# Attention in a macaron block: stacked q and k turned by transposing DMA transfers instead of TensorE

## Chip, cores and metric

One core of one Trainium2 chip. The metric is device time in microseconds of one execution of the program, inputs in HBM to output in HBM.

## What is computed

Eight sequences of 512 tokens, width 128, go through half an expert layer, an attention layer and half an expert layer again. The attention is what matters here:

```
q, k, v = heads of layernorm(x) @ Wq, Wk, Wv      # 8 q heads, 4 kv heads, 16 wide
q, k = rope(q), rope(k)
scores = q @ k.T * 0.25 + head_scales * (q[:3] . dirs) * (k[:3] . dirs)
allowed = (j <= i) & ((j < 4) | (j >= i - 127))   # a window of 128 and 4 sink tokens
out = softmax(where(allowed, scores, -inf)) @ v
x = x + out.reshape(...) @ Wo
```

The expert layer sends each token to one of 16 experts (top 1, limited capacity), in float32.

## The kernel before, in words

The program has four stages in a row: routing of all tokens, the experts, attention, the experts once more. Attention runs batch by batch; a batch (one sequence) is four tiles of 128 tokens, so there are 32 tiles. The routing of the second expert layer is woven into attention two batches behind.

Every engine has its own program, written out for all batches by `for b in range(-3, B + 2): step(b)`. Engines meet only at semaphores. In step (b, t), with k = 4b + t, PE works on several tiles at once: scores of tile k + 1, turned scores of tile k, values of tile k - 1, output of tile k - 2, and the turn of q and k of tile k + 2.

Scores need float32 accuracy from bfloat16 products, so q and k are split into bfloat16 parts and stacked: each head of q and k becomes 96 columns (KR, six parts of 16). DVE writes the stacks `qs` and `ks` for one batch in two halves (`stack`, L1238 to L1253). Each stack has tokens on partitions; the products need the 96 columns on partitions, so they must be turned:

- PE turns the eight q heads of a tile into bank 4 (`turn_q`, L683 to L688), after the stack is ready and bank 4 is free.
- ACT copies the bank into rows 0 to 95 of `qT` (L967).
- PE turns the four k heads into bank 4 (`turn_k`, L690 to L694) once q is copied, and ACT copies them into `kT` (L988).

`scores` (L696, matmuls on L707) waits for the copy of k and computes scores with queries on partitions. DVE takes the masked maximum of each head (`maxima`, L1197), the sinks' too (`sink_scores`, L712), splits its negative into three bfloat16 parts (L1213 to L1216), PE turns these (`turn_max`, L743) and ACT copies them into rows 96 to 107 of `qT` (L1005). Rows 96 to 107 of `kT` hold ones and zeros, loaded from a table at the start (L468). So `turned_scores` (L733, L736), with 108 rows, gives scores with keys on partitions and the maximum already taken off. ACT takes the exponential (L975, L978), PE multiplies with the values (L768, L776), turns the sums (L784), turns the output (L790) and projects it (L795), and DVE adds it to x (L1258). Bank 4 is shared by `turn_q`, `turn_k`, `turn_out` and the routing's turn; a `Bank` object makes each wait for the copy out of the one before.

SP issues the plain transfers. Ahead of attention it reloads x batch by batch (L515), then fills the second slots buffer with eight transfers (L517), and then writes out one batch after another as its adds are done (L518 to L521):

```
for a in range(PAIRS):
    sp.dma_start(slots_p[1][a], fresh[:]).then_inc(fresh_out[1], 16)
for b in range(B):
    sp.wait_ge(x_added, TB * (b + 1))
    sp.dma_start(out_b[b], xall[:, TB * b:TB * (b + 1), :]).then_inc(out_written, 16)
```

POOL clears constants at the very start (L1335 to L1338), takes reciprocal roots for the norms (L1342), scatters tokens to slots (L1352), rotates q and k (L432 to L435) and copies v (L1397).

Of the kernel before, what the change touches and what calls it, by code (L numbers as in the profile page):

```python
# [17 lines left out]
BF16 = mybir.dt.bfloat16  # L18
# [5 lines left out]
P = 128  # L24
# [27 lines left out]
def constants():  # L52
# [43 lines left out]
    for k, c in cols16.items():  # L96
        ath[k] = (o, o + c)
        o += c
    rows = np.zeros((MR, KV, T), np.float32)
    for r in range(MR):  # L100
        rows[r, r // 3] = 1.0
    bf16 = mybir.dt.np(BF16)
    return (np.concatenate(list(tabs.values()), 1), at, np.concatenate(list(tabs16.values()), 1).astype(bf16), ath,
            rows.astype(bf16))

# [44 lines left out]

def macaron(nc, x, Wq, Wk, Wv, Wo, head_scales, head_dirs, gate_w, w1, w2, out):
    cf, at, ch, ath, kr_ones = constants()
    cf_d = nc.inline_tensor(cf, "tables")
    ch_d = nc.inline_tensor(ch, "tables16")
    ones_d = nc.inline_tensor(kr_ones, "max_rows")
    cf_d, ch_d, ones_d = (a.ap() if hasattr(a, "ap") and callable(a.ap) else a for a in (cf_d, ch_d, ones_d))

# [11 lines left out]
    with ctx:  # L169
        def sb(name, shape, dt=F32):  # L170
            return ctx.enter_context(nc.sbuf_tensor(name, shape, dt))
# [81 lines left out]
        rest = sb("rest", [P, TB, H + KV, HD])  # L253
        qs = sb("qs", [P, TB, H, KR], BF16)
        ks = sb("ks", [P, TB, KV, KR], BF16)
        qT = sb("qT", [KR + MR, KV, G, TB, P], BF16)
        kT = sb("kT", [KR + MR, KV, TB, P], BF16)
        mx = sb("mx", [P, H])
# [19 lines left out]
        yps = [b6[:, 0:CAP], b7[:, 0:CAP]]  # L278
        b4h = b4[:, :].bitcast(BF16)
        b6h = b6[:, :].bitcast(BF16)  # L280
# [61 lines left out]

        q_turned = sem("q_turned")
        q_copied = sem("q_copied")
        k_turned = sem("k_turned")
        k_copied = sem("k_copied")
        v_copied = sem("v_copied")
# [20 lines left out]

        N_WEIGHTS = 7
        ST = TB - 1  # L370
# [70 lines left out]
        def _(sp):  # L441
# [25 lines left out]
            sp.dma_start(hs4[:, :], head_scales.unsqueeze(0).to_broadcast([P, H])).then_inc(weights_in, 16)  # L467
            sp.dma_start(kT[KR:KR + MR].rearrange("r k t p -> r k (t p)"), ones_d).then_inc(weights_in, 16)  # L468
            sp.dma_start(x1_d, x_rows).then_inc(x_copied, 16)
# [46 lines left out]
            for a in range(PAIRS):  # L516
                sp.dma_start(slots_p[1][a], fresh[:]).then_inc(fresh_out[1], 16)  # L517
            for b in range(B):  # L518

                sp.wait_ge(x_added, TB * (b + 1))  # L520
                sp.dma_start(out_b[b], xall[:, TB * b:TB * (b + 1), :]).then_inc(out_written, 16)  # L521
            experts(1)
# [5 lines left out]
        def _(pe):  # L528
# [153 lines left out]

            def turn_q(n, t, bb, b, d):  # L683
                pe.wait_ge(a_stacked, bb * 2 + (t // 2 + 1))
                bank4.take(pe, b, q_copied, lambda b: b * TB + d + 1)
                for h in range(H):
                    last = turn(b4h[0:KR, P * h:P * (h + 1)], qs[:, t, h, :], identb)  # L687
                last.then_inc(q_turned, 1)  # L688

            def turn_k(n, t, b, d):  # L690
                bank4.take(pe, b, k_copied, lambda b: b * TB + d + 1)
                for j in range(KV):
                    last = turn(b4h[0:KR, P * j:P * (j + 1)], ks[:, t, j, :], identb)
                last.then_inc(k_turned, 1)  # L694

            def scores(n, t):  # L696

                pe.wait_ge(k_copied, n + 1)
                lo = 0 if t else P
                for h in range(2):  # L700

                    wait(pe, st_exp, n * 2 + h - 3)
                    for jj in range(2):
                        j = 2 * h + jj
                        bank = sc[h][:, jj, :].rearrange("p (g k) -> p g k", g=G)
                        for g in range(G):
                            last = mm(bank[:, g, lo:2 * P], qT[0:KR, j, g, t, :],  # L707
                                      kT[0:KR, j, t - 1:t + 1, :] if t else kT[0:KR, j, t, :],
                                      start=(g == 0), stop=(g == G - 1), skip_group_check=True)
                    last.then_inc(s_ready, 1)  # L710

            def sink_scores(t, b):  # L712

                bank7.take(pe, b, ps_diff, lambda b: b * ST + t)
                cols = b7[:, 0:H * SINKS].rearrange("p (h s) -> p h s", s=SINKS)
                if t == 1:
                    mm(cols, identb, tab16["sink1"].unsqueeze(1).to_broadcast([P, H, SINKS]), start=True, stop=False, skip_group_check=True)
                for h in range(H):
                    last = mm(cols[:, h, :], qT[0:KR, h // G, h % G, t, :], kT[0:KR, h // G, 0, 0:SINKS],
                              start=(t > 1 and h == 0), stop=(h == H - 1), skip_group_check=True)  # L720
                last.then_inc(sink_ready, 1)

            def turned_scores(n, t, h, more):
# [5 lines left out]
                for jj in range(2):  # L729
# [5 lines left out]
                    for kb in range(lo, 2):  # L735
                        last = mm(bank[:, kb], kT[:, j, t - 1 + kb, :], qT[:, j, :, t, :], start=False, stop=(kb == 1), skip_group_check=True)  # L736
                last.then_inc(st_ready, 1)
# [59 lines left out]
            def step(b):  # L797
                for t in range(TB):
# [10 lines left out]
                    if has(e, TILES) and te:  # L809
                        turn_sinks(te, be, b)  # L810
                    if has(d, TILES):
                        turn_q(d, td, bd, b, t + 2)
                    if has(f, TILES):
# [3 lines left out]
                    if has(e, TILES):  # L817
                        values(e, te, 0, be)
                    if has(d, TILES):
                        turn_k(d, td, b, t + 2)  # L820
                    if has(k, TILES):
# [38 lines left out]
        def _(act):  # L860
# [89 lines left out]
            def step(b):  # L950
                for t in range(TB):
# [8 lines left out]
                    if has(e, TILES) and te:  # L960
# [3 lines left out]
                        nc.scalar.copy(pskT[:, :], b6[0:H * SINKS, 0:P]).then_inc(ps_copied, 1)  # L964
                    if has(d, TILES):
                        act.wait_ge(q_turned, d + 1)
                        nc.scalar.copy(qT[0:KR, :, :, td, :].rearrange("r k g q -> r (k g) q"),  # L967
                                       b4h[0:KR, :].rearrange("r (h q) -> r h q", h=H)).then_inc(q_copied, 1)
                    for h in range(2):
# [13 lines left out]
                        if h == 0 and t == 3 and has(b - 1, B):  # L983
                            r_norm_wait(b - 1 + B)
                            normalise((b - 1) * TB, xn, rstd[0], nbias, r_xn, (0, 1))
                        if h == 0 and has(d, TILES):
                            act.wait_ge(k_turned, d + 1)
                            nc.scalar.copy(kT[0:KR, :, td, :], b4h[0:KR, 0:KV * P].rearrange("r (k q) -> r k q", k=KV)).then_inc(k_copied, 1)  # L988
                    if has(f, TILES):
# [43 lines left out]
        def _(dve):  # L1033
# [200 lines left out]

            q5 = qs[:].rearrange("p t h (s d) -> p t h s d", s=NP)
            k5 = ks[:].rearrange("p t h (s d) -> p t h s d", s=NP)

            def stack(bb, half):  # L1238
# [4 lines left out]

                wait(dve, k_turned, (bb - 1) * TB + 2 * half + 2)
                two = slice(2 * half, 2 * half + 2)
# [80 lines left out]
        def _(pool):  # L1326
# [10 lines left out]
            link(gp.memset(nhalf[:], -0.5))  # L1337
            gp.memset(vaug[:, :, :, HD:2 * HD], 1.0)  # L1338

            def rstds(g, ve, r, var, done):  # L1340
# [106 lines left out]
```

## Time and profile before

| | |
|---|---|
| median of 3 runs | 605.74 us (605.1 to 607.04) |
| profiled execution | 606.0 us, its span 604.2 us |
| routing, experts | 0 to about 70 us, about 70 to 168 us |
| attention with the second routing | about 168 to 504 us |
| experts again | about 504 to 604 us |
| mean granted TensorE clock | 0.932 of full speed |

How to read it: the span goes from the first to the last instruction. "Busy" adds up the times in which an engine works. The chain that ended last is followed back from the end: at each step to what released the instruction, or to the one before it on its engine. Only work on that chain sets the time. In groups of instructions, the numbers after the count are busy us and mean ns of one, then the idle time just before them and what ended it.

### The profile page before, as it was taken

The page shows a single profiled execution, that of the slowest core. Times are in us where ns is not written, and L with a number is a line of the kernel's source. Part 1 is how long each engine was busy: PE and PEld are TensorE (multiplying, and loading weights), DVE is VectorE, ACT ScalarE, POOL GpSimd, SP SyncE. Part 2 cuts the span into 40 slices and gives each one's busy share as a digit, 9 for nine tenths or more (in the row PEclk, how much of TensorE's full clock was granted, in tenths as well). Part 3 has the DMA queues.
Part 4 walks back from the last instruction along what each step waited for, and adds up shares of the span by engine and source line. Part 5 has one row for each costly group of instructions (what it writes and reads, how often), then busy time and mean ns, then how long its engine had stood idle before and what let it go on. Part 6 is the DMA issues. An engine that isn't in the chain of part 4 may idle for free.

```text
span 604.2 us, 11001 instructions
## 1 busy us (share of the span) xinstructions
PE 481.9 (80%) x3080; PEld 316.9 (52%) x3083; DVE 346.8 (57%) x1826; ACT 315.0 (52%) x624; POOL 221.5 (37%) x266
## 2 busy tenths in 40 slices
PE   4444399999455789999998999998999936999991
PEld 3333166666223556565565655556565523766660
DVE  4654223332229778969979797988957142333320
ACT  5333153434234477676777768676776431443430
POOL 2767203535634050410515244061212232053555
PEclk9999999999877699989999999999999756999996
DMA  8831235454336000000000000000001012455440
GB/s 285 252 116 50 64 103 161 149 166 124 122 90 230 4 2 1 19 1 2 19 10 23 11 23 11 10 29 10 28 7 32 16 33 63 145 152 160 141 123 29
DMA packets 44697, 45.59 MB, mean 75 GB/s; under 512 B 4919, under 2 KB 34000, under 8 KB 44616
## 3 DMA queue, kind: packets, MB, share of 16 engines
q1 hardware_dynamic: 40040, 36.79, 20.0%
q0 software_dynamic: 4608, 8.22, 4.0%
q8 instruction: 22, 0.36, 0.3%
q14 instruction: 27, 0.22, 0.1%
HBM read 29.27 MB, written 19.17 MB: 80 GB/s over the span
## 4 chain that ended last, share of the span: by engine, by line
PE 45%; DVE 27%; issue 11%; ACT 5%; POOL 5%; DMA 4%; SPq 1%; POOLq 0%; DVEq 0%; ACTq 0%
PE sc L599 11%; DVE junk L1197 11%; PE b L609 7%; PE b L588 4%; PE b L768 4%; PE sc L707 3%; POOL slots L1352 2%; DMA slots<-pay,slot_i 2%; PE b L555 2%; PE b L623 2%; PE b L679 2%; POOL x L1372 2%; ACT qT L1005 2%; PE b L776 1%; ACT xn L866 1%
## 5 line engine op out<-in xcount | busy, mean ns | idle before, releaser
L1197 DVE CUSTOM_DVE_ANT_0 junk<-sc,cht 128x256 bf16<-128x256 f32 (+1 forms) x256 | 82.2, 387 | 9.0 <-PE sc L707 7.4
L911 ACT ACTIVATE hT<-sc 128x320 f32<-128x320 f32 x128 | 56.0, 437 | 53.4 <-PE sc L599 33.8
L1352 POOL DMA_INDIRECT slots<-pay,slot_i x64 | 63.5, 992 | 53.4 <-DVE slot_i L1115 25.9
L599 PE MATMUL sc<-enT,w1s 128*128 128x320 f32 x256 | 74.9, 436 | 0.5 <-DVE enT L1160 0.2
L609 PE MATMUL b<-hT,w2s 128*128 128x320 f32 x256 | 73.8, 433 | 0.0
L1397 POOL COPY vaug<-vall 128x64 f32<-128x64 f32 x32 | 8.4, 266 | 176.5 <-PE b L776 113.4
L768 PE MATMUL b<-probs,vaug 128*32 128x256 f32 x448 | 62.6, 395 | 0.0
L1372 POOL DMA_INDIRECT out<-yrow,ytok x40 | 38.9, 973 | 58.9 <-DVE yrow L1170 48.3
L1372 POOL DMA_INDIRECT x<-yrow,ytok x40 | 38.9, 972 | 58.7 <-DVE yrow L1170 46.9
L599 PEld LDWEIGHTS sc<-enT,w1s 128*128 128x128 f32 x256 | 47.5, 190 | 21.2 <-issue 3.1
L975 ACT ACTIVATE probs<-sc 128x1024 f32<-128x1024 f32 x48 | 49.1, 1022 | 17.9 <-PE sc L736 17.7
L609 PEld LDWEIGHTS b<-hT,w2s 128*128 128x128 f32 x256 | 47.4, 190 | 17.7
L1152 DVE TENSOR_SCALAR en<-rows 128x128 f32<-128x128 f32 (+1 forms) x80 | 22.6, 368 | 53.0 <-DMA rows<-slots 50.5
L918 ACT COPY yT<-b 128x320 f32<-128x320 f32 x32 | 13.6, 425 | 68.0 <-PE b L609 37.1
L733 PE MATMUL sc<-cht 128*128 128x512 bf16 (+1 forms) x128 | 45.1, 358 | 2.9 <-DVE mx L1197 2.3
L736 PE MATMUL sc<-qT,kT 108*128 108x256 bf16 x224 | 45.0, 274 | 0.0
L967 ACT COPY qT<-b 96x1024 bf16<-96x1024 bf16 x32 | 32.2, 1006 | 18.5 <-PE b L687 18.5
L1170 DVE SCALAR_TENSOR_TENSOR yrow<-b,rows 128x128 f32<-128x128 f32 x80 | 22.2, 344 | 33.5 <-PE b L623 33.5
L536 PE MATMUL sc<-cht 128*128 128x512 bf16 x39 | 14.8, 529 | 31.1 <-DMA slots<-pay,slot_i 18.7
L1159 DVE COPY enT<-b 128x512 f32<-128x512 f32 x16 | 11.1, 692 | 46.7 <-PE b L588 46.7
L866 ACT ACTIVATE xn<-xall,nbias,rstd 128x128 f32<-128x128 f32 x64 | 27.1, 485 | 19.2 <-DVE nbias L1066 17.8
L1005 ACT COPY qT<-b 12x1024 bf16<-12x1024 bf16 x32 | 32.1, 1004 | 1.7 <-PE b L743 1.0
(146 smaller groups left out, 963.1 us busy)
## 6 DMA issues: line engine op xcount, KB each, us to landing
w1s<-in_L_ffn_w SPq DMA_DIRECT2D x32, 256.0 KB
w2s<-in_L_ffn_w SPq DMA_DIRECT2D x32, 256.0 KB
slots<-fresh SPq DMA_DIRECT2D x16, 330.0 KB, 4.5
rows<-slots SPq DMA_DIRECT2D x16, 330.0 KB
xall<-in_L_attn_x SPq DMA_DIRECT2D x8, 256.0 KB
xall<-x SPq DMA_DIRECT2D x8, 256.0 KB, 2.7
out<-xall SPq DMA_DIRECT2D x8, 256.0 KB
slots<-pay,slot_i POOLq DMA_INDIRECT x64
```

What stands on the lines that cost most here:

```text
L599: mm(hid[f], w1s[a][:, P * f:P * (f + 1)], enT[:, :, HALF * a:HALF * (a + 1)], start=True, stop=True).then_inc(e_hid, 1)
L609: last = mm(yps[a], w2s[a][:, f, :], hT[a][:, f, :], start=(f == 0), stop=(f == FC - 1))
L733: mm(bank[:, lo:], identb, tab16["turned_window"].rearrange("p (b q) -> p b q", b=2)[:, lo:].unsqueeze(2).to_broadcast([P, 2 - lo, G, P]), ...
L736: last = mm(bank[:, kb], kT[:, j, t - 1 + kb, :], qT[:, j, :, t, :], start=False, stop=(kb == 1), skip_group_check=True)
L768: last = mm(b5[2 * HD * j:2 * HD * (j + 1), 0:G * P], vaug[:, t - 1 + kb, j, :], probs[t % 2][:, j, kb].rearrange("p g q -> p (g q)"), sta ...
L866: nc.scalar.activation(dst[:, t, :], tiles(n0 + t, 1).rearrange("p a d -> p (a d)"), ACT.Identity, scale=r[:, t:t + 1], bias=nb[:, t:t + 1 ...
L911: nc.scalar.activation(hT[a][:, f, :], hid[f], ACT.Gelu_apprx_tanh).then_inc(e_gelu, 1)
L975: nc.scalar.activation(probs[t % 2][:, 2 * h:2 * h + 2].rearrange("p j b g q -> p j (b g q)"), sc[h][:], ACT.Exp).then_inc(st_exp, 1)
L1005: nc.scalar.copy(qT[KR:KR + MR, :, :, tc, :].rearrange("r k g q -> r g k q"), b6h[KR:KR + MR, 0:G * P].rearrange("r (g q) -> r g q", g=G). ...
L1197: ins = v.tensor_tensor_reduce(junk[:, H // 2 * h + i, lo:], sc[h][:, i // G, 2 * P * (i % G) + lo:2 * P * (i % G + 1)], tab16["window"][: ...
L1352: gp.indirect_dma_start(out=slots_d[phase], out_offset=bass.IndirectOffsetOnAxis(ap=slot_i[s][:, t:t + 1], axis=0), in_=pay[s][:, t, :], i ...
L1372: gp.indirect_dma_start(out=to, out_offset=bass.IndirectOffsetOnAxis(ap=ytok[u][:, c:c + 1], axis=0), in_=yrow[u][:, c, :], in_offset=None ...
```

## The change

The stacks are padded to 128 columns a head. For each tile SP issues two transposing transfers, from `qs` to `qT` and from `ks` to `kT`, inside SBUF. `turn_q`, `turn_k` and both copies on ACT go. PE keeps the order of the rest, and the banks keep their places. New waits: SP waits for the stack, for the transfer of the same kind before, and for the turned scores that read the place in `qT` or `kT` before; `scores` waits for both transfers of its tile; `stack` waits for the transfers that read the stack before. The writing of out moves into SP's loop. Because all 128 rows of `kT` are now written by the transfer, the ones come from the padding of `ks`, which POOL sets at the start, and the table and its load go. The four sink keys of a batch are copied on ACT into a tile `kS` of their own.

```
-        qs = sb("qs", [P, TB, H, KR], BF16)
-        ks = sb("ks", [P, TB, KV, KR], BF16)
-        qT = sb("qT", [KR + MR, KV, G, TB, P], BF16)
-        kT = sb("kT", [KR + MR, KV, TB, P], BF16)
+        qs = sb("qs", [P, TB, H, P], BF16)
+        ks = sb("ks", [P, TB, KV, P], BF16)
+        qT = sb("qT", [P, KV, G, TB, P], BF16)
+        kT = sb("kT", [P, KV, TB, P], BF16)
+        kS = sb("kS", [KR, KV, SINKS], BF16)
...
-        N_WEIGHTS = 7
+        N_WEIGHTS = 6
...
-            sp.dma_start(kT[KR:KR + MR].rearrange("r k t p -> r k (t p)"), ones_d).then_inc(weights_in, 16)
...
             for a in range(PAIRS):
                 sp.dma_start(slots_p[1][a], fresh[:]).then_inc(fresh_out[1], 16)
-            for b in range(B):
-                sp.wait_ge(x_added, TB * (b + 1))
-                sp.dma_start(out_b[b], xall[:, TB * b:TB * (b + 1), :]).then_inc(out_written, 16)
+            sp.wait_ge(padded, 2)
+            def step(b):
+                for t in range(TB):
+                    d = b * TB + t + 2
+                    bd, td = b + (t + 2) // TB, (t + 2) % TB
+                    if has(d, TILES):
+                        wait_apart(sp, a_stacked, bd * 2 + (td // 2 + 1))
+                        if td == 0:
+                            wait_apart(sp, k_sink, bd)
+                        if not isinstance(d, int) or d:
+                            wait_apart(sp, q_in, d * 16)
+                        wait_apart(sp, st_ready, (d - 3) * 2)
+                        sp.dma_start_transpose(qT[:, :, :, td, :].rearrange("r k g q -> r (k g) q"), qs[:, td].rearrange("p h c -> p (h c)")).then_inc(q_in, 16)
+                        wait_apart(sp, k_in, d * 16)
+                        wait_apart(sp, st_ready, (d - 2) * 2)
+                        sp.dma_start_transpose(kT[:, :, td, :], ks[:, td].rearrange("p h c -> p (h c)")).then_inc(k_in, 16)
+                    if t == 3 and has(b - 1, B):
+                        sp.wait_ge(x_added, b * TB)
+                        sp.dma_start(out_b[bass.ds(b - 1, 1)].rearrange("b p t d -> (b p) t d"), tiles((b - 1) * TB, TB)).then_inc(out_written, 16)
+            for b in range(-3, B + 2):
+                step(b)
...
             def scores(n, t):
-                pe.wait_ge(k_copied, n + 1)
+                wait_apart(pe, q_in, n * 16 + 16)
+                wait_apart(pe, k_in, n * 16 + 16)
...
             def sink_scores(t, b):
+                if t == 1:
+                    pe.wait_ge(k_sink, b + 1)
...
-                    last = mm(cols[:, h, :], qT[0:KR, h // G, h % G, t, :], kT[0:KR, h // G, 0, 0:SINKS],
+                    last = mm(cols[:, h, :], qT[0:KR, h // G, h % G, t, :], kS[:, h // G, :],
...
-                    if has(d, TILES):
-                        turn_q(d, td, bd, b, t + 2)
...
-                    if has(d, TILES):
-                        turn_k(d, td, b, t + 2)
...
-                    if has(d, TILES):
-                        act.wait_ge(q_turned, d + 1)
-                        nc.scalar.copy(qT[0:KR, :, :, td, :].rearrange("r k g q -> r (k g) q"),
-                                       b4h[0:KR, :].rearrange("r (h q) -> r h q", h=H)).then_inc(q_copied, 1)
...
-                        if h == 0 and has(d, TILES):
-                            act.wait_ge(k_turned, d + 1)
-                            nc.scalar.copy(kT[0:KR, :, td, :], b4h[0:KR, 0:KV * P].rearrange("r (k q) -> r k q", k=KV)).then_inc(k_copied, 1)
+                        if h == 0 and t == 3 and has(b + 1, B):
+                            wait_apart(act, k_in, (b + 1) * (16 * TB) + 16)
+                            wait_apart(act, sink_ready, (b + 1) * ST)
+                            nc.scalar.copy(kS[:], kT[0:KR, :, 0, 0:SINKS]).then_inc(k_sink, 1)
...
-                wait(dve, k_turned, (bb - 1) * TB + 2 * half + 2)
+                wait_apart(dve, q_in, (bb - 1) * (16 * TB) + (2 * half + 2) * 16)
+                wait_apart(dve, k_in, (bb - 1) * (16 * TB) + (2 * half + 2) * 16)
...
             gp.memset(vaug[:, :, :, HD:2 * HD], 1.0)
+            gp.memset(qs[:].rearrange("p t h c -> p (t h c)"), 0.0).then_inc(padded, 1)
+            link(gp.memset(ks[:].rearrange("p t h c -> p (t h c)"), 0.0))
+            for j in range(KV):
+                ins = gp.memset(ks[:, :, j, KR + 3 * j:KR + 3 * j + 3], 1.0)
+            ins.then_inc(padded, 1)
```

## Rows read from the trace of the kernel before

**Rows 1.** The page's first part: busy us, share of the span, instructions.

```profile
PE 481.9 (80%) x3080; PEld 316.9 (52%) x3083; DVE 346.8 (57%) x1826; ACT 315.0 (52%) x624; POOL 221.5 (37%) x266
```

**Rows 2.** The chain that ended last, 200 to 470 us, shares by line.

```profile
by line: DVE junk L1197 23.1%; issue 7.9%; PE b L768 6.3%; PE sc L707 5.0%; PE b L679 3.2%; ACT qT L1005 3.0%; PE b L776 2.6%; DVE nrest L1214 2.6%; PE sc L733 2.5%; ACT xn L866 2.4%; DVE nm L1213 2.3%; PE sc L736 2.1%; PE b L795 2.0%; PE b
```

**Rows 3.** Stretches: from:to, length, each engine's busy us, PE clock, DMA share, GB/s.

```profile
189.00:191.00 2.00, 0.66 (x4) 0.45 (x4) 1.99 (x12) 1.25 (x2) 1.74 (x2) 0.50 1.04 388
...
195.00:197.00 2.00, 0.38 (x2) 0.10 (x2) 1.07 (x4) 1.02 (x2) 1.92 (x4) 0.50 0.75 277
197.00:199.00 2.00, 1.38 (x7) 1.19 (x8) 1.79 (x7) 0.80 (x2) 0.48 (x3) 0.50 0.00 1
...
280.00:320.00 40.00, 36.82 (x321) 23.30 (x318) 35.24 (x196) 30.01 (x56) 11.42 (x16) 1.00 0.04 11
```

**Rows 4.** The chain: start us, us, what; scores of the first and last tile.

```profile
191.16 0.62 PE sc L707 x4
...
459.19 0.88 PE sc L707 x8
```

**Rows 5.** Groups of instructions of the whole execution: the turns, their copies, a small copy.

```profile
L967 ACT COPY qT<-b 96x1024 bf16<-96x1024 bf16 x32 | 32.2, 1006 | 18.5 <-PE b L687 18.5
...
L687 PE MATMUL b<-cht,qs 128*96 128x128 bf16 x256 | 21.7, 233 | 2.1 <-DVE ks L1252 2.1
...
L988 ACT COPY kT<-b 96x512 bf16<-96x512 bf16 x32 | 18.3, 573 | 7.7 <-PE b L693 7.7
...
L693 PE MATMUL b<-cht,ks 128*96 128x128 bf16 x128 | 14.0, 234 | 2.9 <-ACT qT L967 2.9
...
L964 ACT COPY pskT<-b 32x128 f32<-32x128 f32 x24 | 6.1, 253 | 6.7 <-PE b L749 6.6
```

**Rows 6.** The chain, 200 to 234 us: first and last of seven turning pieces.

```profile
200.66 0.94 PE b L687 x8
...
229.62 0.35 PE b L693 x4
```

**Rows 7.** The chain, 234 to 460 us: first and last of ten such pieces.

```profile
261.67 0.85 PE b L687 x8
...
440.02 0.48 ACT kT L988
```

**Rows 8.** PE in order of time: last turned scores of a step, scores two steps later.

```profile
274.15 0.27 PE L736 MATMUL sc<-qT,kT 108*128 108x256 bf16 x1
...
287.75 1.04 PE L707 MATMUL sc<-kT,qT 96*128 96x256 bf16 x8
```

**Rows 9.** The page's DMA issues: KB each, median us to landing.

```profile
xall<-x SPq DMA_DIRECT2D x8, 256.0 KB, 2.7
```

**Rows 10.** The page's DMA queues: packets, MB, share of 16 engines.

```profile
q1 hardware_dynamic: 40040, 36.79, 20.0%
```

**Rows 11.** SP's queue in order of time: the fills.

```profile
187.39 6.83 SPq L517 DMA_DIRECT2D slots<-fresh  x8
```

**Rows 12.** The chain: shares from 187 to 198 us; a settled cast.

```profile
by line: DVE junk L1197 15.5%; ACT qT L967 9.2%; ACT qT L1005 9.2%; DVE nm L1213 8.6%; PE b L687 8.3%; PE b L693 6.1%; PE sc L707 5.6%; ACT kT L988 5.4%; DVE nm L1215 4.9%; DVE nrest L1214 4.5%; PE b L672 4.3%; issue 4.0%; PE b L743 3.6%; D
...
246.49 0.20 DVE nm L1213
```

**Rows 13.** All engines in order of time at the start; in brackets idle time before.

```profile
0.74 0.64 POOL L1335 MEMSET fresh<- 128x655 f32 x1 [0.29 <-POOLq L1437]
...
1.52 0.31 POOL L1338 MEMSET vaug<- 128x256 f32 x1
...
5.31 1.04 POOL L1342 TENSOR_TENSOR rstd<-veps,nhalf 128x4 f32<-128x4 f32 x1 [3.48 <-DVE veps L1062]
...
14.52 0.17 DVE L1115 TENSOR_SCALAR slot_i<-slot 128x4 int32<-128x4 f32 x1
...
16.61 1.17 POOL L1352 DMA_INDIRECT slots<-pay,slot_i  x1 [5.59 <-DMA slots<-fresh]
```

More of the change, by code:

```diff
@@ L98, in constants @@
         o += c
-    rows = np.zeros((MR, KV, T), np.float32)
-    for r in range(MR):
-        rows[r, r // 3] = 1.0
     bf16 = mybir.dt.np(BF16)
     return (np.concatenate(list(tabs.values()), 1), at, np.concatenate(list(tabs16.values()), 1).astype(bf16), ath,
-            rows.astype(bf16))
+            )
 class Count:
@@ L151, in macaron @@
 def macaron(nc, x, Wq, Wk, Wv, Wo, head_scales, head_dirs, gate_w, w1, w2, out):
-    cf, at, ch, ath, kr_ones = constants()
+    cf, at, ch, ath = constants()
     cf_d = nc.inline_tensor(cf, "tables")
     ch_d = nc.inline_tensor(ch, "tables16")
-    ones_d = nc.inline_tensor(kr_ones, "max_rows")
-    cf_d, ch_d, ones_d = (a.ap() if hasattr(a, "ap") and callable(a.ap) else a for a in (cf_d, ch_d, ones_d))
+    cf_d, ch_d = (a.ap() if hasattr(a, "ap") and callable(a.ap) else a for a in (cf_d, ch_d))
     slots_d = [nc.dram_tensor(f"slots{i}", (E * CAP, ROW), F32, kind="Internal").ap() for i in range(2)]
@@ L278, in macaron @@
         yps = [b6[:, 0:CAP], b7[:, 0:CAP]]
-        b4h = b4[:, :].bitcast(BF16)
         b6h = b6[:, :].bitcast(BF16)
@@ L341, in macaron @@
         a_vsink = sem("a_vsink")
[L343 to L346, printed above, removed]
+        padded = sem("padded")
+        q_in = sem("q_in")
+        k_in = sem("k_in")
+        k_sink = sem("k_sink")
         v_copied = sem("v_copied")
@@ L681, in a_project @@
                 last.then_inc(a_qkv, 1)
[L683 to L694, printed above, removed]
             def scores(n, t):
-                pe.wait_ge(k_copied, n + 1)
+                wait_apart(pe, q_in, n * 16 + 16)
+                wait_apart(pe, k_in, n * 16 + 16)
                 lo = 0 if t else P
@@ L735, in turned_scores @@
                     for kb in range(lo, 2):
-                        last = mm(bank[:, kb], kT[:, j, t - 1 + kb, :], qT[:, j, :, t, :], start=False, stop=(kb == 1), skip_group_check=True)
+                        last = mm(bank[:, kb], kT[0:KR + MR, j, t - 1 + kb, :], qT[0:KR + MR, j, :, t, :], start=False, stop=(kb == 1), skip_group_check=True)
                 last.then_inc(st_ready, 1)
@@ L1233, in bend @@
                 v.tensor_tensor(rest[:], roped[:], part1[:], ALU.subtract).then_inc(a_bent, 1)
-            q5 = qs[:].rearrange("p t h (s d) -> p t h s d", s=NP)
-            k5 = ks[:].rearrange("p t h (s d) -> p t h s d", s=NP)
+            q5 = qs[:, :, :, 0:KR].rearrange("p t h (s d) -> p t h s d", s=NP)
+            k5 = ks[:, :, :, 0:KR].rearrange("p t h (s d) -> p t h s d", s=NP)
             def stack(bb, half):
```

## The prediction

> **What bounds the kernel now.** I read the page's busy shares first, then the chain that ended last, then the attention stage by stretches. PE is busy for 80% of the span and DVE for 57% [rows 1], which looks like a TensorE kernel; the change sits in attention, though, and there the chain says otherwise. From 200 to 470 us the largest single entry is DVE's masked maximum on L1197 with 23.1%; the turn of q on L687 and its copy on L967 are not among the first [rows 2]. In a settled stretch (280 to 320) PE is busy 36.8 of 40 us and DVE 35.2 [rows 3]: they are almost equally loaded and hand work to each other once per tile. Scores of the first tile start at 191.16 and those of the last at 459.19 [rows 4], so a tile costs (459.19 - 191.16) / 31 = 8.65 us. The reader should keep two things apart: what is taken off an engine, and what of it lay on the chain.
>
> **What the change takes off.** Per tile PE loses eight turns of q and four of k, ACT loses the two copies out of bank 4. By the lines, that is 21.7 + 14.0 us of PE and 32.2 + 18.3 us of ACT [rows 5]: 1.1 us and 1.6 us of each 8.65 us tile. If attention were bound by either engine alone, that would be 36 to 50 us. But only pieces on the chain count. Between 200 and 234 us seven pieces of L687, L693, L967 and L988 stand in it, 0.94 + 1.01 + 0.58 + 0.93 + 0.35 + 0.45 + 0.35 = 4.6 us [rows 6]; from 234 to 460 only ten, together 3.7 us [rows 7]. In the other steps DVE goes from one tile's maxima straight through its routing, means and stacking to the next tile's maxima, and PE and ACT were waiting anyway.
>
> *Steady part (234 to 460).* At most 3.7 us goes. ACT gets a new copy, kS, once per batch; the nearest row is the copy of a 32x128 bank at 253 ns [rows 5], so eight cost 2.0 us. It stands just where the copy of kT stood in the fourth step of a batch, the step in which ACT's run (normalising, exp, oT) is the chain, so in most of those pieces 0.25 takes the place of 0.5. I take a gain of 2.2 us; ends: a gain of 3.7, a loss of 2.0 (no relief, every kS copy on the chain).
>
> *Does the new wait bite there?* SP sends k of tile n+3 when the turned scores of tile n are finished, and right behind it q of tile n+4. The turned scores that end at 274.42 release the k that the scores at 287.75 need [rows 8]: 13.3 us of cover, and q has a step more. A pair of transfers may therefore take up to 8.65 us without anybody waiting. What would be queued behind a late one: on SP the next pair and the writing of out; on PE everything, since scores come first in a step; on DVE the stacking of the next batch, which waits for the transfers that read the old stack. The writes of out move in between the pairs; each waits for an add a step or more in the past, the last one for the last add as before. The load of the ones rows (L468) goes, long before anything needs it. All three cost nothing.
>
> *What a pair costs.* No row shows a transposing transfer. A pair is 256 KB of q and 128 KB of k. Cheap end: a plain transfer of 256 KB of the same queue lands 2.7 us after its issue [rows 9], and the engines move 388 GB/s when full [rows 3], so 384 KB flow in 1.0 us, with about 2.0 us of fixed time. Dear end of the plain kind: the natural piece is one head's row of 128 columns in bfloat16, 256 B, 1,536 pieces for a pair; the SP queue's packets took 20.0% of 16 engines' 604.2 us for 40,040 packets, 48 ns each [rows 10], and 1,536 / 16 x 48 ns = 4.6 us. Those packets are longer (919 B on average), so this leans high for the bytes, low for any work of turning. I take 4.6 us: under 8.65, so nothing in the steady part. The Trainium skill ("Advanced Engine Details and Errata", X-Bar Transpose) says that transposing transfers are as fast as ordinary ones on this chip. By that the cheap end would hold and the sum below would come out 3.6 us lower; no run here shows it yet.
>
> *The start of attention.* Here there is no cover. Before, PE turns q and k of tile 0 as soon as they are stacked, and scores start at 191.16 [rows 4]. The transfers stand on SP behind the eight fills of the second slots buffer, whose issue runs from 187.39 for 6.83 us [rows 11]; SP is free at 194.22. Nor is the queue: the DMA engines are full from 189 on, at 0.75 from 195 to 197, and idle from 197 [rows 3], so the fills flow until about 196.5. The first pair then lands at 196.5 + 1.0 = 197.5 at best, at 196.5 + 4.6 + 2.0 = 203.1 if the fixed time comes on top, and at 196.5 + 4.6 = 201.1 if that overlaps the fills, which I take. Scores of tile 0 are late by 201.1 - 191.2 = **9.9 us** (6.3 to 11.9). DVE is in order and stands at the maxima of tile 0, PE stands at its scores, so the whole pipeline moves; nothing at its end waits for anything but attention.
>
> *The first steps (191 to 234).* Some comes back. In the first step DVE splits the maximum (L1213 to L1215) beside POOL's rotation of q and k: 8.6 + 4.5 + 4.9% of the 11 us from 187 to 198, 2.0 us, where a settled one of the three takes 0.2 [rows 12]. Ten microseconds later POOL is done: some 1.3 us saved. Of the 4.6 us of turning on the chain I count 1.5: around 204 DVE's split of the maximum is ready within 0.3 us of the copies that go, so it is next late; around 210 to 215 PE alone leads. PE's clock is at 0.50, the lower of its levels, from 189 to 199 [rows 3], after a pause; the pause now is longer, the steps then are as slow, so I cost it at nothing. Sum -2.8 (ends 0 and -5.9).
>
> *The start of the kernel.* POOL clears the padded stacks, 4,096 and 2,048 elements a partition. 655 elements took 0.64 us and 256 took 0.31 [rows 13]: 0.83 ns each, 5.5 us with four small ones. POOL had 3.48 us idle there, so the first reciprocal root comes 2.0 us later. The first scatter waited 5.59 us for the fills while its slots were ready at 14.69 against its start at 16.61 [rows 13]: 1.9 us of cover. Cost 0; without it 2.0.
>
> **The sum.** Profiled execution 606.0 us (604.2 us of span and 1.8 around; the median is 605.74): 606.0 + 9.9 - 2.8 - 2.2 + 0 = **610.9**, slower by 0.8%. The ends added: 606.0 + 6.3 - 5.9 - 3.7 = 602.7 and 606.0 + 11.9 + 2.0 + 2.0 = 621.9.
>
> **The rivals.** *A, faster: PE's and ACT's relief is worth more than the chain says.* Place: the steps in which DVE waits for PE's scores. DVE is idle 4.8 of 40 us there [rows 3], 27 us from 234 to 460; if the turns held up a third to a half of that, 9 to 13 us go instead of 2.2 and the time is 600 to 604. It decides from 7.1 us on, where the steady gain with the first steps' outweighs the late start. For it: PE at 92%, and most pieces of PE on the chain follow each other without gaps. Against: DVE's own run fills two of four steps entirely. *B, no change: a cheap pair.* At 1.0 us a pair, and with the first steps giving back 4, it ends at 606.0 + 6.3 - 4 - 2.2 = 606.1. *C, much slower: the pairs don't keep up.* If the twelve 128x128 blocks of a tile are moved one after another, each with a transfer's own time, the point is 8.65 / 12 = 0.72 us a block. At the 2.7 us of a plain transfer a tile takes 32 us and attention 31 x 23.8 = 737 us more, 1,340 us; at 1 us a block 31 x 3.35 = 104 us more, 710 us. Against it: one instruction names all eight blocks, over 128 partitions and 16 engines. This is also what would happen if the transfer is not really turned on its way but written element by element. The Trainium skill ("VectorE: DVE Perf Modes", The three transpose paths) gives 1,309 ns for a 128x128 block by DMA and 390 ns by TensorE. As a rate, an estimate from that page is 12 x 1.309 = 15.7 us a tile and 31 x 7.06 = 219 us more, some 825 us; as a latency of one block it fits my price.
>
> **Chances.** The forecast (607.8 to 622) 0.56, A 0.16, B 0.16, C 0.12. About 0.3% (1.8 us) is what a measurement of this kernel tells from no change. So faster 0.16, same 0.16, slower 0.56 + 0.12 = 0.68. The range is 602.5 to 622: both ends of the sum; it leaves out C and the lower half of A, 0.20. The slower case's own range is 607.8 to 622.
>
> **What would show it.** Right: the first scores on L707 at 198 to 203 instead of 191.16, waiting for a DMA into qT or kT; later hardly any wait of PE or DVE for these transfers; the distance of scores in settled batches within 0.2 us of before; PE and ACT less busy, DVE the same. Wrong: the first scores before 197 or after 204; a step of under 8.3 us (A); PE waiting for kT in every tile, with a step over 9 us (C); the first scatter after 17 us.

## The result and the profile after

The changed kernel takes **610.86 us** (median of 10 runs, 608.14 to 616.30), the one before 605.73 (10 runs, 599.62 to 607.04): a ratio of 1.0103 [1.0062, 1.0143]. The forecast was 610.9. That agreement is better than its steps deserve, and in part luck. Two of them missed, and a loss and a gain in TensorE's clock, neither of them in the sum, nearly cancel in the profiled execution. That execution took 608.93 us with a span of 607.1; against the profile of before the span is 2.9 us longer, the medians differ by 5.1. Executions of this kernel spread, and their mean granted clock goes with it (before: 598.60 us at 0.944, 607.16 at 0.927). So the steps are read from single traces, and the whole from ratios.

The page's first part and the row of SP's queue, which answer to [rows 1, 10]:

```profile
PE 457.0 (75%) x2696; PEld 289.4 (48%) x2699; DVE 346.4 (57%) x1826; ACT 269.2 (44%) x568; POOL 227.1 (37%) x272
...
q1 hardware_dynamic: 91216, 49.33, 32.6%
```

PE lost 24.9 us of busy time and ACT 45.8; DVE kept its own. The steps stand in the start of the scores, one row a tile. After, PE in order of time (start us, us, what; idle time ahead in brackets), tiles 0, 5, 25 and 31:

```profile
198.97 1.01 PE L711 MATMUL sc<-kT,qT 96*128 96x128 bf16 x8 [13.54 <-DMA kT<-ks]
...
240.50 1.04 PE L711 MATMUL sc<-kT,qT 96*128 96x256 bf16 x8
...
414.81 1.04 PE L711 MATMUL sc<-kT,qT 96*128 96x256 bf16 x8
...
466.25 1.04 PE L711 MATMUL sc<-kT,qT 96*128 96x256 bf16 x8
```

The same view of before, tiles 5 and 25 (for tile 0 see [rows 4]; tile 31 starts at 459.03 in this view):

```profile
233.64 1.04 PE L707 MATMUL sc<-kT,qT 96*128 96x256 bf16 x8
...
411.10 1.04 PE L707 MATMUL sc<-kT,qT 96*128 96x256 bf16 x8
```

The lateness at each point, and what each stretch gave:

| | before | after | late by | the stretch |
|---|---|---|---|---|
| scores of tile 0 | 191.16 | 198.97 | 7.81 | +7.81 |
| tile 5 | 233.64 | 240.50 | 6.86 | -0.95 |
| tile 25 | 411.10 | 414.81 | 3.71 | -3.15 |
| tile 31 | 459.03 | 466.25 | 7.22 | +3.51 |
| end of span | 604.2 | 607.1 | 2.9 | -4.3 |

The reader should see five terms where the prediction had three besides a zero. The last two belong to the clock. Windows of after (from:to, length, each engine's busy us, PE clock, DMA share, GB/s):

```profile
204.00:220.00 16.00, 13.02 (x64) 7.18 (x65) 12.15 (x64) 4.68 (x8) 0.00 (x0) 0.50 0.27 52
...
420.00:424.00 4.00, 3.36 (x26) 2.18 (x25) 3.64 (x21) 2.54 (x6) 0.45 (x2) 1.00 0.33 66
424.00:428.00 4.00, 3.30 (x26) 1.90 (x24) 3.53 (x19) 0.00 (x0) 0.76 (x1) 0.69 0.26 56
428.00:432.00 4.00, 4.00 (x17) 1.39 (x17) 2.80 (x17) 1.84 (x2) 0.00 (x0) 0.50 0.01 2
...
476.00:480.00 4.00, 4.00 (x31) 2.15 (x31) 0.00 (x0) 3.74 (x7) 3.09 (x4) 1.00 0.14 42
```

The same windows of before:

```profile
204.00:220.00 16.00, 13.12 (x92) 8.32 (x91) 12.33 (x66) 8.86 (x16) 4.98 (x7) 0.79 0.01 2
...
428.00:432.00 4.00, 3.94 (x42) 2.40 (x41) 3.83 (x24) 2.90 (x6) 0.88 (x1) 1.00 0.27 82
476.00:480.00 4.00, 4.00 (x19) 2.45 (x17) 0.81 (x4) 0.62 (x2) 0.00 (x0) 0.50 0.00 0
```

From 204 to 220 PE is busy 13 us in both, but after it spends them at 0.50 (the 1.2 GHz level) on 64 matmuls, before at a mean of 0.79 on 92. The same window isn't the same work, as after is then some 7 us late. The window of before that begins as long behind the scores of tile 0 reads 0.61:

```profile
196.19:212.19 16.00, 12.82 (x81) 8.60 (x81) 12.25 (x61) 7.06 (x11) 1.29 (x4) 0.61 0.02 7
```

From 424 to 440 after falls again (0.69, 0.50, 0.93, 0.60 by stretches of 4 us), before doesn't, and tiles 25 to 28 take 28.24 us against 24.05. From 476 it is the other way round.

Where the late start comes from: SP's queue of after in order of time, which answers to [rows 11].

```profile
186.82 6.63 SPq L512 DMA_DIRECT2D slots<-fresh  x8
193.54 2.26 SPq L527 DMA_TRANSPOSE qT<-qs  x1
195.84 1.44 SPq L531 DMA_TRANSPOSE kT<-ks  x1
```

The pair goes out right behind the eight fills, and scores start 3.1 us after the second of the two is issued. Is there a wait later? All waits of PE, DVE, ACT and POOL from 195 to 470 us that name a transfer (us in total, times, longest):

```profile
PEld sc L711 <- DMA qT<-qs: 13.9, 1, 13.9
PE sc L711 <- DMA kT<-ks: 13.5, 1, 13.5
...
ACT kS L988 <- DMA kT<-ks: 5.7, 1, 5.7
```

Once each, all for tile 0. In the other 31 tiles no engine waits for a turn.

### The profile page after: what moved, and what is told of

Its sections match the earlier page's. It is cut to its first block, busy times and chain, and to the rows that moved or that the text cites. A ratio compares the mean times of both kernels' runs of the same rounds, so it can differ in the third digit from the quotient of the medians.

```text
span 607.1 us, 10306 instructions
## 1 busy us (share of the span) xinstructions
PE 457.0 (75%) x2696; PEld 289.4 (48%) x2699; DVE 346.4 (57%) x1826; ACT 269.2 (44%) x568; POOL 227.1 (37%) x272
## 3 DMA queue, kind: packets, MB, share of 16 engines
q1 hardware_dynamic: 91216, 49.33, 32.6%
## 4 chain that ended last, share of the span: by engine, by line
PE 40%; DVE 26%; issue 10%; DMA 7%; POOL 5%; ACT 4%; another core or an unknown queue 4%; SPq 1%; DVEq 0%; POOLq 0%; ACTq 0%
DVE junk L1197 11%; PE sc L615 9%; PE b L625 5%; PE b L774 4%; PE b L604 3%; DMA xall<-x 3%; PE sc L711 2%; PE b L571 2%; DMA slots<-pay,slot_i 2%; POOL slots L1358 2%; PE sc L739 2%; ACT qT L1005 2%; PE sc L742 2%; PE b L563 1%
## 5 line engine op out<-in xcount | busy, mean ns | idle before, releaser
L739 PE MATMUL sc<-cht 128*128 128x512 bf16 (+1 forms) x128 | 47.3, 375 | 6.4 <-DVE mx L1197 5.4
L742 PE MATMUL sc<-qT,kT 108*128 108x256 bf16 x224 | 47.6, 286 | 0.0
L711 PE MATMUL sc<-kT,qT 96*128 96x256 bf16 (+1 forms) x256 | 32.0, 271 | 13.5 <-DMA kT<-ks 13.5
```

The costliest lines, as they stand in the source:

```text
L711: last = mm(bank[:, g, lo:2 * P], qT[0:KR, j, g, t, :], kT[0:KR, j, t - 1:t + 1, :] if t else kT[0:KR, j, t, :], start=(g == 0), stop=(g = ...
L739: mm(bank[:, lo:], identb, tab16["turned_window"].rearrange("p (b q) -> p b q", b=2)[:, lo:].unsqueeze(2).to_broadcast([P, 2 - lo, G, P]), ...
L742: last = mm(bank[:, kb], kT[0:KR + MR, j, t - 1 + kb, :], qT[0:KR + MR, j, :, t, :], start=False, stop=(kb == 1), skip_group_check=True)
```

## The experiments

Each is compared with the kernel before, run beside it. Extra turns and copies go into places that nobody reads, so the output stays as it is.

**The fills behind the pairs.** Is it the fills that make tile 0 late, or the transfer itself?

```
-            for a in range(PAIRS):
-                sp.dma_start(slots_p[1][a], fresh[:]).then_inc(fresh_out[1], 16)
...
                         sp.dma_start_transpose(kT[:, :, td, :], ...).then_inc(k_in, 16)
+                    if d == 2:
+                        for a in range(PAIRS):
+                            sp.dma_start(slots_p[1][a], fresh[:]).then_inc(fresh_out[1], 16)
```

> The changed kernel with one thing moved: SP sends the eight fills of the second slots buffer after the pair of tile 2 instead of ahead of the pair of tile 0. Theory (the late start comes from standing behind the fills): the stack is ready at about 187.3 us, a pair then needs its issue of 1.2 + 1.2 us and 2.4 us of landing, so the first scores start at 191.5 to 192.5 instead of 198.97, everything after moves by 6.5 to 7.5 us, and the time is 602 to 605 us. Rival (the transfers themselves are slow to arrive, the fills only coincide): first scores at 196 or later, time 608 or more. Rival (the fills now collide with later pairs): first scores early, but scores of tile 3 or 4 wait for qT or kT by several us, and the gain is under 3 us.

Measured: 603.26 us, ratio 0.9998 [0.9957, 1.0039]. Its SP queue and its first scores:

```profile
186.97 1.35 SPq L525 DMA_TRANSPOSE qT<-qs  x1
188.37 1.26 SPq L529 DMA_TRANSPOSE kT<-ks  x1
...
199.09 6.06 SPq L532 DMA_DIRECT2D slots<-fresh  x8
```

```profile
191.69 1.01 PE L712 MATMUL sc<-kT,qT 96*128 96x128 bf16 x8 [6.89 <-DMA kT<-ks]
```

With an empty queue ahead, scores start 0.53 us later than with TensorE's turning. So 7.28 of the 7.81 us are the order of SP's queue. Where the fills now stand, no engine waits for a transfer after tile 0. Not all of it is kept, though: tiles 0 to 5 take 43.04 us here and 41.53 in after, 1.1 us of that in the first step, so at tile 5 this kernel is 5.8 us ahead.

**TensorE's turns given back.** Eight and four turns a tile into bank 4, at the places where `turn_q` and `turn_k` stood. If PE's relief bought the steady gain, the gain goes.

```
+            def idle_turns(b, n):
+                bank4.drain(pe, b)
+                for h in range(n):
+                    turn(b4h[0:KR, P * h:P * (h + 1)], cht[:, 0:KR], identb)
...
+                    if has(d, TILES):
+                        idle_turns(b, H)
...
+                    if has(d, TILES):
+                        idle_turns(b, KV)
```

> The changed kernel with PE given its old load back: twelve turns a tile (eight, then four, at the old places) of a constant table into bank 4, which nobody reads. Theory (the drop of TensorE's granted clock to 0.50 between 424 and 440 us, after PE had been doing less, cost the 4.2 us that the last batches lost): the granted clock stays at 1.00 there, the distance from the scores of tile 25 to those of tile 31 is 48 us or less instead of 51.4; the distance over a settled batch goes from 35.3 back to at most 35.7, as PE is hardly the bound. Time 606 to 610. Rival (the drop has nothing to do with PE's load): the clock falls in the same place, and the time is 611 to 615, as the turns come on top.

Measured: 604.27 us, 1.0034 [0.9987, 1.0080]: with 384 turns that nobody reads, the changed kernel is 6.6 us **faster** by the medians, and 0.7% (some 4 us) by the two ratios to the kernel before, whose intervals overlap. A settled batch (tiles 10 to 14) takes 35.37 us against 35.32 without the turns and 35.67 before; tiles 5 to 25 take 174.80 against 174.31 and 177.46. So in these traces PE's relief is worth 0.5 of the 3.15 us there. The gain lies at tiles 0 to 5 (40.65 us against 41.53) and 25 to 31 (47.51 against 51.44). Windows of this kernel at those places:

```profile
204.00:220.00 16.00, 13.12 (x93) 8.32 (x91) 12.66 (x73) 5.59 (x10) 0.62 (x2) 0.72 0.28 55
...
428.00:432.00 4.00, 3.94 (x40) 2.73 (x39) 3.75 (x24) 2.41 (x6) 1.29 (x2) 1.00 0.64 119
```

The clock is what differs: 0.72 and 1.00, where after has 0.50 and 0.50. One trace doesn't tie both of these to the turns; the runs below tell them apart.

**ACT's copies given back**, in size and place, from a constant into tiles that nobody reads.

```
+                    if has(d, TILES):
+                        nc.scalar.copy(dumps[td]..., cht[0:KR, 0:512]...)
...
+                        if h == 0 and has(d, TILES):
+                            nc.scalar.copy(dumpk[td][:, :], cht[0:KR, 0:512])
```

> The changed kernel with ACT given its old load back: two copies a tile of the old sizes (96x1024 and 96x512, bfloat16) at the old places, from a constant table into tiles that nobody reads. Theory (the 0.36 us that a settled batch gained, 35.68 to 35.32, came from ACT's run in the last step of a batch): a settled batch takes 35.6 to 35.9 us again, 0.3 to 0.6 more than without, and the time is 2 to 5 us above the changed kernel's, 613 to 616. Rival (the gain came from PE's turns): a settled batch stays at 35.3, the time within 1.5 us of the changed kernel's.

Measured: 610.59 us, 1.0114 [1.0069, 1.0159], so the expected 613 to 616 didn't come; by the ratio nothing can be told from after. The trace can: the settled batch takes 35.83 us, 0.51 more than after, and tiles 5 to 25 take 176.67, 2.36 more than after. That its batch lies 0.16 above before's may come from its copies, which are a little dearer than those of [rows 5]:

```profile
L970 ACT COPY dump<-cht 96x1024 bf16<-96x1024 bf16 x32 | 33.3, 1042 | 0.0
...
L989 ACT COPY dumpk<-cht 96x512 bf16<-96x512 bf16 x32 | 19.4, 606 | 0.0
```

So most of the steady gain came from ACT's copies, which put some 2.4 us back, and only 0.5 from PE's turns. About 1.0 of the 3.15 us is no relief at all but the clock, which in before falls from 260 to 264 us. Windows of before, then of after:

```profile
256.00:264.00 8.00, 6.86 (x49) 4.75 (x48) 5.89 (x37) 5.54 (x11) 2.21 (x3) 0.79 0.01 2
...
256.00:264.00 8.00, 6.06 (x45) 3.60 (x45) 7.83 (x37) 4.73 (x10) 7.64 (x10) 1.00 0.31 41
```

The 1.0 us is an estimate from two steps of before: tile 7 to 8 takes 9.32 us and tile 8 to 9 takes 9.39, where the same steps one batch later take 9.07 and 8.64.

**The turns early alone, and late alone.** Which stretch pays for a lighter PE? The two cuts belong to two kernels, named here behind the sign #.

```
+                    if has(d, TILES) and k < 22:     # early
...
+                    if 22 <= k < TILES + 2:          # late
```

> The changed kernel with the turns that nobody reads only up to step 21, the complement of the kernel that had them from step 22 on. The turns in all tiles took 6.6 us off the changed kernel, those from step 22 on nothing. Theory (the clock of the first steps, which stayed at 0.50 until 220 us, and not that of the last batch, is what the turns mend): 604 to 607 us, the distance from the scores of tile 0 to those of tile 5 at most 41 us instead of 41.5. Rival (turns are needed everywhere, as the clock also falls late): 608 to 611 us, with the clock at 0.50 somewhere between 424 and 440.

> The changed kernel with the same twelve turns that nobody reads, but only from step 22 on, in the last ten tiles and the two steps behind them. Theory (clock): no drop between 424 and 440 us, tile 25 to tile 31 in 48 us or less, and a time 2 to 4 us under the changed kernel's, 606 to 609, with the runs closer together than the 608 to 616 of the changed kernel. Rival (the drop is not tied to PE's load): the clock falls as before, time 611 or more.

Measured: early 606.56 us, 1.0019 [0.9987, 1.0052], so 4.3 of the 6.6 us by the medians; late 612.94, 1.0163 [1.0096, 1.0229], nothing. The theory that late turns hold the clock through tiles 25 to 31 falls. Windows of the kernel with late turns:

```profile
420.00:424.00 4.00, 3.48 (x25) 2.29 (x25) 3.83 (x22) 2.88 (x7) 0.23 (x1) 1.00 0.26 53
424.00:428.00 4.00, 3.89 (x33) 2.73 (x34) 3.38 (x19) 0.08 (x1) 0.98 (x1) 0.71 0.30 65
```

The clock falls at 424 with the turns running and PE busy for 3.89 of 4 us. What the turns do early is plain: tiles 0 to 5 take 39.67 us against 41.53. The fall near 424 doesn't go with the turns. Tiles 25 to 31 take 46.97 to 51.44 us in the five changed kernels without turns there (after 51.44, ACT's copies 48.84, early turns 48.44, fills behind 48.36, warming alone 46.97) and 47.51 to 48.76 in the five with them. Why the clock falls there in some traces is left open, and the 3.51 us that after lost can't be laid to its lighter PE.

**Warming ahead.** Sixty matmuls for nobody while PE waits for the first pair (`warm(60)` ahead of the scores of tile 0): is the slow clock of the first steps set by the pause ahead of them, or by the steps?

> The changed kernel with 60 matmuls of 128x512 that nobody reads in front of the scores of tile 0, where PE waits from 184 to 199 us, and nothing else. Theory (the prediction's gain of the first steps failed to come because the clock stayed at 0.50 until 220): the clock is back at 1.00 by 212 us, tile 0 to tile 5 takes 39 to 40.5 us instead of 41.5, and the time is 608.5 to 610. Rival (a lighter PE cannot hold the clock in those steps, whatever went before): clock at 0.50 until 216 or later, 41.2 us or more, 610 to 612.

Measured: 609.77 us, 1.0065 [1.0026, 1.0103], within the range of the theory; its trace speaks for the rival. Windows of this kernel:

```profile
184.00:204.00 20.00, 15.83 (x76) 7.73 (x76) 11.38 (x60) 3.15 (x9) 8.03 (x12) 1.00 0.75 214
204.00:208.00 4.00, 2.77 (x14) 2.06 (x15) 3.18 (x11) 1.59 (x2) 0.00 (x0) 0.58 0.51 98
208.00:220.00 12.00, 9.02 (x49) 4.92 (x47) 9.03 (x51) 3.08 (x6) 0.00 (x0) 0.50 0.29 56
...
424.00:440.00 16.00, 13.62 (x110) 7.87 (x110) 14.43 (x87) 8.81 (x16) 2.60 (x5) 1.00 0.36 59
```

PE enters the first scores (200.80) at 1.00 and is back at 0.50 ahead of those of tile 1 (206.41). Tiles 0 to 5 take 41.17 us, 0.36 less than after. It is the steps, then: they don't keep the clock that the pause had cost. From 424 to 440 the clock stays at 1.00 here, with no turns at all.

**Every transfer sent twice**, one behind the other, with the scores waiting for both. How much cover does a pair have?

```
+                        wait_apart(sp, q_in, d * 32 + 16)
+                        sp.dma_start_transpose(qT...).then_inc(q_in, 16)
...
+                        wait_apart(sp, k_in, d * 32 + 16)
+                        sp.dma_start_transpose(kT...).then_inc(k_in, 16)
```

> The changed kernel with every transposing transfer sent twice, the second after the first has landed, and all waits for both. Theory (13 us of cover in the settled steps, none at the start): the first scores start 4 to 6 us later, at 203 to 205; a settled batch takes 35.3 us as before, within 0.1; the time is 612 to 618. Rival (the transfers are near their limit in the settled steps): a settled batch takes 36 us or more and PE waits for qT or kT in every batch, the time over 620.

Measured: one run, 631.05 us, span 629.2, above the expected 612 to 618. Scores of tile 0 start at 205.55. Of the 22.1 us more in the span than after, 6.6 are there, 2.3 in the next step, 2.9 at tile 8 and 6.0 at tile 20 (a step of 15.26 us for 9.21); the settled batch is 35.32, as in after. The chain of waits of this kernel, one tile's four transfers (start us, us, what):

```profile
269.29 2.45 DMA kT<-ks
...
271.76 1.19 SPq L535
...
273.06 3.05 DMA qT<-qs
...
276.13 1.23 SPq L529
...
277.46 2.53 DMA kT<-ks
```

One after the other they take 277.46 - 269.29 = 8.2 us a tile, against a step of some 8.8. It just holds. Ahead of the late step at tile 20 one transfer of k took 4.89 us by the chain of waits, and what that step lost is not made good: tile 25 is 18.9 us behind after, as tile 20 is. The cover is real, and a doubled turn about uses it up. The two late steps were not expected.

**Putting the two gains together.** Fills behind the pairs and TensorE's unread turns throughout:

> Both edits that helped, together: the fills behind the pair of tile 2, and twelve turns a tile that nobody reads in the old places of PE's program, in all tiles. Theory (two separate losses, the late start and a lower granted clock of a lighter PE): the gains add up, 610.9 - 7.6 - 6.6 = 597 us, 595 to 599, with the mean granted clock at 0.94 or more and the clock at 1.00 from 212 us to the last tile. Rival (both act through the same thing, the time at which the first steps run): no better than the better one alone, 602 to 604.

Measured: **600.36 us**, 0.9946 [0.9904, 0.9988]. It beats both kernels, the one before by half a per cent. By the medians the two edits give 10.5 us together, where they gave 7.6 and 6.6 alone, so the expected 597 was not reached. The profiled execution, 3.1 us under the median at 597.22 (span 595.4, mean clock 0.951), shows 6.2 us at the start (tile 0 at 192.73, 1.57 late instead of 7.81), tile 31 at 455.26 and no fall of the clock until 476. Against the kernel with the fills behind, which differs by the turns alone and starts within 1.1 us of it, tiles 0 to 5 take 40.18 us for 43.04. The window of that kernel, then of this one:

```profile
204.00:220.00 16.00, 12.50 (x67) 6.61 (x66) 10.91 (x58) 6.55 (x12) 3.54 (x6) 0.64 0.57 146
...
204.00:220.00 16.00, 12.35 (x104) 7.66 (x104) 14.05 (x78) 7.54 (x15) 5.83 (x8) 0.95 0.71 174
```

Three variations. Turns in the last four steps too:

> As the kernel with both edits, but the turns that nobody reads go on for the last four steps too, in which no tile is turned any more. Theory (in the kernel before, the clock fell to 0.50 at 473 us, in the last tiles' steps, and that cost about 4 us): the clock stays at 1.00 until about 480 us in all runs, and the time is 1 to 4 us under the kernel with both edits. Rival (the fall there has another cause or comes anyway with the end of attention): the same time within 1 us, or up to 2 us more for the turns on the chain.

602.42 us, 0.9960 [0.9922, 0.9997]: no gain over the two together. In its trace the clock falls with the turns running, near 424 and again in the last steps:

```profile
420.00:424.00 4.00, 4.00 (x31) 2.44 (x29) 3.83 (x24) 0.43 (x1) 0.00 (x0) 0.57 0.05 17
476.00:480.00 4.00, 4.00 (x28) 2.24 (x28) 0.95 (x4) 0.35 (x2) 0.00 (x0) 0.70 0.00 0
```

`warm(30)` ahead of tile 0:

> The kernel with both edits (fills behind tile 2's pair, turns that nobody reads in all tiles) and 30 matmuls of 128x512 that nobody reads in front of the scores of tile 0, where PE waits from 184 to 192 us. Theory (the first steps run at the lower clock because PE paused ahead of them): the clock is 1.00 from 184 to 192, tile 0 to tile 5 takes 38 to 39.5 us instead of 40.2, and the time is 1 to 2 us less, 598.5 to 599.5. Rival (the waits of the first steps themselves let the clock fall): the clock is at 0.50 again by 196, tile 0 to tile 5 within 0.5 us of 40.2, the same time.

601.11 us, 0.9925 [0.9894, 0.9956] in another set of runs: not to be told from it either; tiles 0 to 5 take 40.56 us against 40.18, and the clock is again at 0.57 from 420 to 424. And the kernel before with such turns in its last four steps, to see whether its own tail can be had back:

> The kernel before, with twelve turns that nobody reads in each of its last four steps, where it has nothing to turn. Theory (the runs of the kernel before lie at 600 us with a mean clock of 0.947 and at 606 us with 0.93 because the clock sometimes falls in the last steps): most runs now lie at 599 to 602, ratio to the kernel before 0.99 to 0.995. Rival: both groups stay as they are, the ratio 1.00 within 0.3%.

602.84 us, 0.9989 [0.9955, 1.0024]. Up to tile 31 its trace is the one of before (459.03); then the clock stays at 1.00 to 484 and the span ends 3.8 us earlier, at 600.4. The trace shows what the upper level is worth there. That the turns bring it is not shown: the ratio proves no gain, the runs (601.84 to 606.79 us) lie within those of before beside them (598.60 to 610.13), and in the kernel with turns to the end the clock fell all the same.

## Why the prediction came out as it did

**Late start, predicted +9.9, measured +7.81.** Mechanism right, the term too large. SP was free at 193.5 (194.2 predicted), the fills flowed until about 196 (196.5; 380 GB/s from 194 to 195, 112 from 196 to 197), but the pair was there 2.8 us after that (kT issued at 195.84, there 2.99 us later, by the chain of waits), where the prediction took 4.6. The count of pieces was right: 51,176 more packets on SP's queue are 1,599 a pair, against 1,536. Their price was not. The queue's busy share grew from 20.0% of 604.2 us to 32.6% of 607.1, so (197.9 - 120.8) x 16 / 51,176 gives 24 ns a packet, half of the 48 ns of [rows 10], which were mean 919 B. A pair then occupies 16 engines for 2.4 us, an estimate, as the times of packets overlap (a DMA share of 1.42 from 196 to 197): nearer to the cheap end than to the value taken. The Trainium skill's statement ("Advanced Engine Details and Errata", X-Bar Transpose) that a transposing transfer is as fast as an ordinary one agrees roughly for the landing (2.4 us for k, 3.05 for q, against 2.7 for a plain 256 KB), not for the flow: 2.4 us against 1.0 for the same bytes at 388 GB/s.

**First steps, predicted -2.8, measured -0.95.** This step failed. Its first half held: DVE's split of the maximum, [rows 12], no longer runs beside POOL.

```profile
201.61 0.18 DVE L1213 CAST nm<-nm 128x8 bf16<-128x8 f32 x1
201.83 0.17 DVE L1214 TENSOR_TENSOR nrest<-nm 128x8 f32<-128x8 f32 x1
202.03 0.19 DVE L1215 CAST nm<-nrest 128x8 bf16<-128x8 f32 x1
```

These three took 0.93 + 0.49 + 0.53 us in before, 0.54 here: 1.4 us, predicted 1.3, and the first step is 5.91 us for 7.37. With the fills moved, where scores meet POOL again, the three take 1.56 us and the step 7.04: the reason is shown. The other half, 1.5 us for the turning, became a loss of 0.5: "the steps then are as slow, so I cost it at nothing" was wrong. The clock came up for good at 220 for 212, which is no more than the late start; but before had some 3.5 us at the upper level ahead of that (an estimate from 0.61 against 0.50 over the like 16 us), and after has none. The loss stands in the step from tile 2 to 3, 10.13 us for 9.41. Giving PE the turns back shortens the stretch by 0.9 to 1.9 us, and by 2.9 with the fills moved; raising the clock ahead of it, by 0.4.

**Steady part, predicted -2.2, measured -3.15 up to tile 25, then +3.51.** Without the 1.0 us of before's clock the gain is some 2.1 us, near the forecast; it came mostly from ACT's copies rather than from a shorter PE, and kS costs little:

```profile
L988 ACT COPY kS<-kT 96x16 bf16<-96x16 bf16 x8 | 1.5, 190 | 5.7 <-DMA kT<-ks 5.7
```

What the sum left out is the fall of the clock at 424, four more microseconds in three tiles, and the one at 260 in before. What the engines gave up, 234 to 460 us of after (before: PE 208.54, DVE 187.27, ACT 166.39):

```profile
234.00:460.00 226.00, 194.30 (x1467) 114.55 (x1468) 187.93 (x1044) 129.24 (x260) 65.92 (x94) 0.98 0.32 57
```

ACT gave up 37 us and PE 14 here; DVE did the same work, and the scores of the last tile came no nearer to those of tile 5.

**The tail, not in the sum, -4.3.** Before's clock is at 0.50 from 476 on, after's at 1.00 until 488. That this is the clock is supported by the kernel before with turns at its end, which holds 1.00 until 484 and gets 3.8 us there.

**The start of the kernel, predicted 0, measured 0.** POOL in order of time, which answers to [rows 13]:

```profile
1.77 3.52 POOL L1340 MEMSET qs<- 128x4096 bf16 x1
5.22 1.83 POOL L1341 MEMSET ks<- 128x2048 bf16 x1
...
7.37 1.04 POOL L1348 TENSOR_TENSOR rstd<-veps,nhalf 128x4 f32<-128x4 f32 x1
...
17.74 1.17 POOL L1358 DMA_INDIRECT slots<-pay,slot_i  x1 [5.17 <-issue]
```

The first root is 2.06 us later (2.0 predicted), but the first scatter is 1.13 later, where the prediction gave it cover: its sign "the first scatter after 17 us" came true. Even so, SP's first reload of x, which waits for the experts, starts at 167.61 (167.87 before). The cover is real and lies further down, in the experts' stage.

**The rivals.** A fell: from tile 5 to 25 the whole gain is 3.15 us instead of 9 to 13, PE's relief is some 0.5 of it, and in the first steps the lighter PE costs more than that. B was half right, the pair is cheap (its flow 2.4 us), but queueing alone makes the start 7.3 us late. C is out: the wait stands for tile 0 only. The Trainium skill ("VectorE: DVE Perf Modes", The three transpose paths) gives 1,309 ns for a 128x128 block by DMA; as a rate it doesn't hold here, where eight blocks land in 3.05 us and twelve take 2.4 us of the engines, and as the latency of one block no run here shows it.

**What is shown and what is not.** Shown by an edit: the fills as the cause of the late start, ACT's copies as most of the steady gain, PE's turns as holding the clock in the first steps. Only argued: that after's better tail is chance of the clock. Open: why the clock falls near 260, near 424 and in the last steps in some traces and not in others; near 424 it does so in kernels with TensorE's turns and without.

## What to carry to other kernels

Before moving work to a queue, look at what already stands in that queue at the one moment when the pipeline has no lead: here one order of sending cost 7.3 us, and everything else moved less than the clock did. Work taken off an engine that isn't last is worth what a chain of waits shows of it, piece by piece; engine totals (36 to 50 us here) say little. And where TensorE is relieved, look at its granted clock stretch by stretch in both traces, and in more than one kernel that has the same stretch, before putting a shorter or longer step down to the change.

## What the hardware showed that was not expected

- Unread work on TensorE made the changed kernel 6.6 us faster by the medians (610.86 to 604.27). In the first steps the granted clock is the reason: with the fills moved, the turns raise it from 0.64 to 0.95 between 204 and 220 us and take 2.9 us off tiles 0 to 5. For the later falls no such tie is seen.
- A transposing transfer inside SBUF is cut into pieces of about 245 B (12.54 MB more in 51,176 packets) that take some 24 ns each, while longer plain pieces of the same queue took 48. SP is held for 1.19 to 1.25 us by the issue of one, where a plain reload of x takes 0.36.
- A clear of 4,096 bfloat16 elements a partition took POOL 3.52 us, 0.86 ns an element: as much as in float32 (0.64 us for 655 with its fixed part).
